# A two-layer kernel on one core: reordering its first stage (loads, weight rooms, log rooms, transposes, exponentials)

## The chip, the cores and the metric

The kernel runs on one core of one Trainium2 chip. The metric is the device time in microseconds (us) from start to end, as the median of three runs: 1117.79 us (1117.60 to 1118.29). Engines are named as in the profile: PE (TensorE), DVE (VectorE), ACT (ScalarE), POOL (GpSimd), SP (SyncE, which here only issues transfers). PEld are PE's weight loads.

## The reference, cut to what matters

The input `x` has 32 images of 32 x 32 positions and 128 channels. Two layers follow, each on a group-normalized copy (32 groups of 4 channels, statistics over an image) and each added to its input:

```
x = x + L0(gn(x), accumulators)      # accumulators: (32, 32, 128, 128), one 128x128 matrix per position
x = x + L1(gn(x), ...)               # attention over the 1024 positions of an image

L0: log_w = log_softmax(log(accumulators), axis=2)        # for each position v,h: over k
    prod  = einsum('vhbk,vhks->vhbs', exp(xs - x_max), exp(log_w - w_max))
    out   = log(prod) + x_max + w_max
L1: A = softmax(5 * (nf W nf^T - max));  h = layernorm(A (x affine_w^T + b));  leaky relu
```

For L0 the maxima cancel: the kernel computes log(sum_k exp(x) w) - log(sum_k w), that is, a matrix product of the exponentials of an image's position with that position's 128 x 128 matrix, the column sums of that matrix, and a difference of two logarithms.

## The kernel before, in words

`X` holds all of `x` on chip: 128 channels (partitions) by 32 images by 1024 positions, float32, 16 MB. The work has two stages. The second (attention, image by image, from about 225 us to the end) isn't touched by the change.

The first stage starts with the loads. SP issues five parameter transfers (L289 to L292), then 16 loads of X of 1 MB (two images each, L294), then 64 loads of weights of 1 MB each (L299). A weight load brings one chunk: the matrices of 16 positions. `Wt` has WS = 4 rooms for chunks; from the fifth load on SP waits until PE is through with the chunk that held the room (`sp.wait_ge(products_ready, ch - WS + 1)`, L298).

While X arrives, DVE takes statistics of each image (`BATCH_NORM_STATS2`, L751, two pieces an image); three images (13, 17, 25) are taken by ACT instead (`statistics`, L515 to L522). The images are gathered in three batches (0 to 11, 12 to 23, 24 to 31). A batch passes `batch_sums`, `batch_squares`, `batch_variances` and `batch_scales` on DVE, with two small products on PE (`sum_groups`, L1161) and two activations on ACT (`roots`, L486 and L488) in between; it ends with the factors RS and NB of its images (L820). ACT then computes the exponentials of the first 128 positions of each image, one activation an image (`exps`, L492): exp(RS x + NB). They go to ET, which has two halves, one for each of two groups of 128 positions (8 chunks).

Then the loop over 64 chunks runs. For a chunk c, each engine does in order:

- PE: `sums(c)` (L1174, column sums of the weights; waits for the load of the chunk and for the logarithms of chunk c-2), `transposes(c-2)` (L1195), `products(c)` (L1184). `products` releases the weight room.
- ACT: four of the 32 exponentials of the next group (L492), then `logs(c)` (L500): the logarithms of products and sums, from PSUM to one of two rooms of `LL`. `logs(c)` waits until the transposes of chunk c-2 have read that room.
- POOL: `difference(c)` (L408): log of products minus log of sums, in place in `LL`.
- DVE: `add_logs(c)` (L850): adds the transposed difference (PSUM, two rooms `TR`) to X, and from the 17th chunk on takes two pieces of statistics of the new X for the second layer (L751, 256 positions a piece).

After the last chunk DVE finishes the statistics, and SP, which waits for the last `add_logs`, starts to spill images; the second stage begins. The order on each engine is that of the code; only semaphores link the engines.

Of the kernel before, what the change touches and what calls it, by code (L numbers as in the profile page):

```python
# [20 lines left out]
LIMIT = 24.0  # L21

KAPPA = LN_EPS**0.5
# [4 lines left out]
CJ = 4  # L28
CP = Q * CJ
NCH = NPOS // CP  # L30
GP = 128
GCH = GP // CP
NGR = NPOS // GP
WS = 4
LOADS = 16
IPL = B // LOADS
PIECES = (2, 4)
# [1 line left out]

BATCHES = ((0, 0, 12), (0, 12, 24), (0, 24, 32), (1, 0, 4), (1, 4, 32))  # L40

BY_ACT = (13, 17, 25)
ACT_UPTO = (0, 2, 3)


TT = NPOS // P
# [18 lines left out]
def build(nc, x, acc, adj_w, aff_w, aff_b, ln_g, ln_b, out, norm_rows, factor_rows):  # L65
    ctx = ExitStack()
    with ctx:
        def sem(name):
            return ctx.enter_context(nc.semaphore(name))

        def sb(name, shape, dt=F32, c=ctx):
            return c.enter_context(nc.sbuf_tensor(name, shape, dt))
# [26 lines left out]
        LL = sb("LL", [P, 2, 2, CJ * C], c=l0)  # L99
        tmp = ExitStack()  # L100
        H = sb("H", [P, P], c=tmp)
        adj_sb = sb("adj_sb", [P, C], c=tmp)
# [66 lines left out]
        stat_steps = sem("stat_steps")  # L169
        stat_sums = sem("stat_sums")  # L170
        stat_roots = sem("stat_roots")
        exps_ready = sem("exps_ready")
        products_ready = sem("products_ready")
        logs_ready = sem("logs_ready")
# [111 lines left out]

        @block.sync
        def _(sp):
            sp.dma_start(adj_sb[:, :], adj_w).then_inc(params_loaded, 16)  # L289
            sp.dma_start(aff_sb[:, :], aff_w).then_inc(params_loaded, 16)  # L290
            for t, v in ((bcol, aff_b), (lbc, ln_b), (gcol, ln_g)):
                sp.dma_start(t[:, :], v.rearrange("(c o) -> c o", o=1)).then_inc(params_loaded, 16)  # L292
# [93 lines left out]
        def _(pool):  # L386
# [18 lines left out]

            def difference(c):
                pool.wait_ge(logs_ready, c + 1)
                pool.tensor_tensor(LL[:, c % 2, 0, :], LL[:, c % 2, 0, :], LL[:, c % 2, 1, :], ALU.subtract)\  # L408
                    .then_inc(diff_ready, 1)

            for c in range(NCH):
# [64 lines left out]

        @block.scalar
        def _(act):
            act.preload_act_table_set("natural_log_exp_and_others")
            act.wait_ge(setup_products, 3)  # L480
            act.activation(squares[:, :], SETUP[:, 2 * C:3 * C], ACT.Square, accum_out=col[:, :]).then_inc(gram_squared, 1)

            def roots(i):
                _, lo, hi = BATCHES[i]
                act.wait_ge(stat_steps, NS * i + 8)
                act.activation(yr[:, lo:hi], vv[:, lo:hi], ACT.Ln).then_inc(stat_roots, 1)  # L486
                act.wait_ge(stat_roots, 2 * i + 1)
                act.activation(yr[:, lo:hi], yr[:, lo:hi], ACT.Exp, scale=-0.5).then_inc(stat_roots, 1)  # L488

            def exps(g, images):  # L490
                for b in images:
                    act.activation(ET[:, g % 2, b, :], X[:, b, g * GP:(g + 1) * GP], ACT.Exp,  # L492
                                   bias=NB[:, b:b + 1], scale=RS[:, b:b + 1]).then_inc(exps_ready, 1)

            def logs(c):
                act.wait_ge(products_ready, c + 1)
                if c >= 2:
                    act.wait_ge(transposed, c - 1)
                u = c % 2
                act.activation(LL[:, u, :, :], PS[:, 2 * u:2 * u + 2, :], ACT.Ln).then_inc(logs_ready, 1)  # L500

            def statistics(j):

# [20 lines left out]


            act.wait_ge(flag_ready, 1)
            for i in range(3):
                if i == 0:
                    statistics(0)
                if i == 1:  # L530
                    statistics(2)
                roots(i)
                if i == 0:
                    statistics(1)
                act.wait_ge(stat_steps, NS * (i + 1))
                exps(0, range(*BATCHES[i][1:]))
            per = B // GCH
            for c in range(NCH):
                g, i = divmod(c, GCH)
                if g + 1 < NGR:  # L540
                    if i == 0 and g:
                        act.wait_ge(products_ready, GCH * g)
                    exps(g + 1, range(i * per, (i + 1) * per))
                logs(c)

            def token_squares(b):
# [186 lines left out]

        @block.vector
        def _(dve):
            dve.wait_ge(params_loaded, 16 * 5)
            dve.wait_ge(consts_made, NCONST)
            dve.tensor_scalar(bB[:, :], ident[:, :], 0.0, bcol[:, :], ALU.mult, ALU.add).then_inc(setup_steps, 1)
            dve.tensor_copy(Whi[:, :], adj_sb[:, :]).then_inc(setup_steps, 1)
            dve.wait_ge(setup_steps, 2)  # L740
            dve.tensor_tensor(Wlo[:, :], adj_sb[:, :], Whi[:, :].bitcast(F32), ALU.subtract).then_inc(setup_steps, 1)
            dve.wait_ge(setup_products, 2)
            dve.tensor_copy(Ac[:, :], SETUP[:, 0:C]).then_inc(setup_steps, 1)
            dve.tensor_scalar(b1[:, :], SETUP[:, C:2 * C], KAPPA, None, ALU.add).then_inc(setup_steps, 1)
            dve.wait_ge(bound_summed, 1)
            dve.tensor_scalar(flag[0:1, 0:1], SETUP[0:1, 3 * C:3 * C + 1], SHARP**4, LIMIT**4, ALU.mult, ALU.is_le)\
                .then_inc(flag_ready, 1)

            def piece(turn, m, b):
                w = NPOS // PIECES[turn]  # L750
# [72 lines left out]
            for i in range(LOADS):  # L823
                dve.wait_ge(image_loaded[i], 16)
                for b in range(i * IPL, (i + 1) * IPL):
                    if b not in BY_ACT:
                        for m in range(PIECES[0]):
                            done = piece(0, m, b)
                if (i + 1) * IPL in [hi for _, _, hi in BATCHES[0:3]]:
                    done.then_inc(stat_pieces, 1)  # L830

                for at, batch in ((5, 0), (11, 1)):
                    if i == at:
                        batch_sums(batch)
                    if i == at + 1:
                        batch_squares(batch)
                    if i == at + 2:
                        batch_variances(batch)
                        batch_scales(batch)
            batch_sums(2)  # L840
            batch_squares(2)
            batch_variances(2)
            batch_scales(2)

            per = NCH // PIECES[1]
            ipc = B // per
            def add_logs(c):
# [5 lines left out]
                if m:  # L853
                    if i == 0:
                        dve.wait_ge(x_added, per * m)
                    for b in range(i * ipc, (i + 1) * ipc):
                        piece(1, m - 1, b)

            for c in range(NCH - 1):
                add_logs(c)  # L860

            def last_pieces(lo, hi):
# [283 lines left out]
        def _(pe):  # L1146
# [42 lines left out]
            def transposes(c):  # L1189
                u = c % 2  # L1190
                pe.wait_ge(diff_ready, c + 1)
                if c >= 2:
                    pe.wait_ge(x_added, c - 1)
                for j in range(CJ):
                    last = pe.transpose(TR[u][:, j * C:(j + 1) * C], LL[:, u, 0, j * C:(j + 1) * C], ident[:, :])  # L1195
# [255 lines left out]
```

## Time and profile before

| what | value |
|---|---|
| median of three runs | 1117.79 us |
| span of the profiled execution | 1118.2 us (its own time by the profile; the three runs are 1117.60 to 1118.29) |
| busy share of the span, PE / DVE / ACT / POOL | 93% / 72% / 82% / 48% |
| first stage: first products start, last products end | 56.98 us, 220.83 us |
| weight loads (64 x 1 MB) from issue to landing, median | 7.5 us |

The span is measured from the first to the last instruction of one execution. A share of busy time is a mean over both stages, which have different limits: for the first stage one has to look at windows and at the timeline. In a timeline row the first number is the start in us, the second the time to the end of the last of `xN` merged instructions; in brackets stands the idle time of the engine before it and what released it. A window row gives for each engine the busy time and the number of instructions, then PE's granted clock, the mean busy share of the 16 transfer engines and the rate.

### The profile page before, as it was taken

How to read it: one execution, taken by the hardware profiler on the slowest of the kernel's cores; microseconds unless marked ns; L12 is line 12 of the kernel's file. 1: busy time of each engine (PE TensorE's matmuls, PEld its weight loads, DVE VectorE, ACT ScalarE, POOL GpSimd, SP SyncE). 2: the span in 40 equal slices, each digit the busy share in tenths (PEclk: the TensorE clock that was granted, in tenths of full speed). 3: DMA queues.
4: the chain of work that ended last, by engine and by line, in shares of the span. 5: the costliest groups of instructions: out<-in, count | busy, mean ns of one | idle time of the engine just before them, and what ended most of it. 6: DMA issues, size and time to landing. Idle time of an engine off the chain costs nothing.

```text
span 1118.2 us, 19802 instructions
## 1 busy us (share of the span) xinstructions
PE 1034.9 (93%) x7144; PEld 784.9 (70%) x7144; DVE 804.3 (72%) x1385; ACT 911.4 (82%) x1703; POOL 536.2 (48%) x267
## 2 busy tenths in 40 slices
PE   1199999968999999999999999999999999999994
PEld 0055555546887877777777777777777788777772
DVE  7723555578777777777777777777777777777776
ACT  1699999538888888888888888888888888888784
POOL 0044455503355555555555555555555555555543
PEclk9999999969999999999999999999999999999998
DMA  8989999730122222222322222223222222222213
GB/s 358 397 330 403 411 404 406 312 151 19 57 77 77 77 76 77 76 76 76 105 104 96 101 107 96 95 80 100 86 77 77 76 76 76 77 77 77 76 57 115
DMA packets 33421, 159.13 MB, mean 142 GB/s; under 512 B 4268, under 2 KB 4904, under 8 KB 23080
## 3 DMA queue, kind: packets, MB, share of 16 engines
q1 hardware_dynamic: 33320, 157.82, 37.1%
q8 instruction: 59, 0.97, 0.4%
q14 instruction: 42, 0.34, 0.1%
HBM read 136.97 MB, written 20.83 MB: 141 GB/s over the span
## 4 chain that ended last, share of the span: by engine, by line
PE 84%; DMA 7%; DVE 4%; ACT 1%; issue 1%; POOL 1%; SPq 1%; POOLq 0%; ACTq 0%; DVEq 0%
PE PS L1207 22%; PE PS L1208 21%; PE PS L1209 21%; PE PS L1225 5%; DMA Wt<-acc 4%; PE PS L1184 4%; PE PS L1174 4%; PE PS L1219 2%; PE PS L1195 2%; DMA X<-x 2%; DVE st L751 2%; PE PS L1213 2%; DMA NU<-factor_rows 0%; SPq L294 0%; PE PS L1240 0%
## 5 line engine op out<-in xcount | busy, mean ns | idle before, releaser
L928 DVE TENSOR_TENSOR Pl<-PS,Ph 128x512 fp32r<-128x512 f32 x512 | 348.1, 690 | 183.6 <-ACT PS L603 178.7
L602 ACT ACTIVATE Ph<-PS 128x512 fp32r<-128x512 f32 x384 | 235.0, 612 | 94.8 <-PE PS L1209 92.1
L603 ACT ACTIVATE PS<-PS 128x512 f32<-128x512 f32 x512 | 305.7, 611 | 7.9 <-PE PS L1209 7.9
L1207 PE MATMUL PS<-Ph,hh 128*128 128x512 f32 x512 | 206.4, 403 | 0.3 <-DVE Pl L928 0.3
L1208 PE MATMUL PS<-Pl,hh 128*128 128x512 f32 x512 | 200.0, 391 | 0.0
L1207 PE MATMUL PS<-uTh,nTh 128*128 128x512 f32 x512 | 199.9, 390 | 0.0
L1209 PE MATMUL PS<-uTh,nTl 128*128 128x512 f32 x512 | 199.6, 390 | 0.0
L1208 PE MATMUL PS<-uTl,nTh 128*128 128x512 f32 x512 | 199.6, 390 | 0.0
L1209 PE MATMUL PS<-Ph,hl 128*128 128x512 f32 x512 | 199.5, 390 | 0.0
L425 POOL TENSOR_TENSOR hl<-X,hh 128x1024 fp32r<-128x1024 f32 (+1 forms) x33 | 77.2, 2339 | 195.4 <-ACT hh L587 169.1
L408 POOL TENSOR_TENSOR LL<-LL 128x512 f32<-128x512 f32 x64 | 82.6, 1290 | 137.5 <-ACT LL L500 137.5
L1207 PEld LDWEIGHTS PS<-Ph,hh 128*128 128x128 f32 x512 | 96.2, 188 | 46.7 <-issue 25.9
L450 POOL TENSOR_TENSOR X<-X 128x1024 f32<-128x1024 f32 x31 | 74.4, 2400 | 102.0 <-DVE X L948 102.0
L850 DVE TENSOR_TENSOR X<-PS,X 128x512 f32<-128x512 f32 x64 | 44.3, 692 | 95.7 <-PE PS L1195 95.7
L1207 PEld LDWEIGHTS PS<-uTh,nTh 128*128 128x128 f32 x512 | 96.2, 188 | 20.8
L1209 PEld LDWEIGHTS PS<-Ph,hl 128*128 128x128 f32 x512 | 96.1, 188 | 20.5
L1209 PEld LDWEIGHTS PS<-uTh,nTl 128*128 128x128 f32 x512 | 96.1, 188 | 20.5
L1208 PEld LDWEIGHTS PS<-uTl,nTh 128*128 128x128 f32 x512 | 96.1, 188 | 20.3
L1208 PEld LDWEIGHTS PS<-Pl,hh 128*128 128x128 f32 x512 | 96.3, 188 | 17.5
L492 ACT ACTIVATE ET<-X,NB,RS 128x128 f32<-128x128 f32 x256 | 104.3, 483 | 1.7 <-DVE NB L820 1.7
L442 POOL TENSOR_TENSOR X<-X 128x1024 f32<-128x1024 f32 (+1 forms) x32 | 76.8, 2401 | 43.5 <-DMA NU<-factor_rows 42.1
L926 DVE CAST Ph<-PS 128x512 fp32r<-128x512 f32 x128 | 87.4, 683 | 3.0 <-ACT PS L603 3.0
(136 smaller groups left out, 1595.5 us busy)
## 6 DMA issues: line engine op xcount, KB each, us to landing
Wt<-acc SPq DMA_DIRECT2D x64, 1024.0 KB, 7.5
out<-X SPq DMA_DIRECT2D x38, 512.0 KB, 2.6
X<-x SPq DMA_DIRECT2D x16, 1024.0 KB, 19.7
SQ<-norm_rows SPq DMA_DIRECT2D x31, 512.0 KB, 3.7
X<-factor_rows SPq DMA_DIRECT2D x31, 512.0 KB, 4.1
NU<-factor_rows SPq DMA_DIRECT2D x31, 512.0 KB, 5.0
X<-out SPq DMA_DIRECT2D x7, 512.0 KB, 5.8
out<-X SPq DMA_DIRECT2D x2, 256.0 KB, 2.4
```

The lines of the kernel that those rows point to most:

```text
L408: pool.tensor_tensor(LL[:, c % 2, 0, :], LL[:, c % 2, 0, :], LL[:, c % 2, 1, :], ALU.subtract)\
L425: return pool.tensor_tensor(hl_.rearrange("p t c -> p (t c)"), hf_, hh_.rearrange("p t c -> p (t c)").bitcast(F32), ALU.subtract)
L442: pool.tensor_tensor(fac_of(b), out_of(b), fac_of(b), ALU.mult).then_inc(output_weighted, 1)
L450: pool.tensor_tensor(xv, xv, out_of(b), ALU.add).then_inc(residual_added, 1)
L492: act.activation(ET[:, g % 2, b, :], X[:, b, g * GP:(g + 1) * GP], ACT.Exp, bias=NB[:, b:b + 1], scale=RS[:, b:b + 1]).then_inc(exps_ready, 1)
L602: act.activation(Ph[:, g % RING, :], sl, ACT.Exp, scale=SHARP)
L603: act.activation(sl, sl, ACT.Exp, scale=SHARP).then_inc(weights_ready, 1)
L926: dve.tensor_copy(Ph[:, r, :], SL[r]).then_inc(weights_cast, 1)
L928: dve.tensor_tensor(Pl[:, r, :], SL[r], Ph[:, r, :].bitcast(F32), ALU.subtract)\
L1207: pe.matmul(out_, lh, rh, start=start, stop=False)
L1208: pe.matmul(out_, lh, rl, start=False, stop=False)
L1209: return pe.matmul(out_, ll, rh, start=False, stop=stop)
```

## The change

- SP issues X first; the five parameter transfers are issued by ACT, ahead of its table load.
- DVE's set-up (three steps on the parameters) moves behind the statistics of the first, second and third load.
- Five weight rooms (WS = 5) and four log rooms (LS = 4). To make space, the builder's scratch for descriptors of dynamic transfers is set to 256.
- Images 21 and 29 move from DVE to ACT (five images by ACT), and ACT's order before the loop is written out.
- In the loop, of each chunk's four exponentials two are scaled by DVE (`normalize`, RS x + NB into ET, four chunks ahead) and ACT then exponentiates both in one activation of 128 x 256 without factors (`shared_exps`).
- PE does `sums(c)`, `products(c)`, and after each odd chunk c the transposes of the chunks c-3 and c-2 together; the last two chunks' transposes follow the loop.

```diff
-WS = 4
+WS = 5
+LS = 4
-BY_ACT = (13, 17, 25)
-ACT_UPTO = (0, 2, 3)
+BY_ACT = (13, 17, 21, 25, 29)
+ACT_UPTO = (0, 3, 5)
+SHARED = 2
 # SP (the five lines of parameters go to the start of ACT's block, as act.dma_start)
-            sp.dma_start(adj_sb[:, :], adj_w).then_inc(params_loaded, 16)
...
 # ACT
+            def shared_exps(g, lo, n):
+                act.wait_ge(normed, n)
+                e = ET[:, g % 2, lo:lo + SHARED, :]
+                act.activation(e, e, ACT.Exp).then_inc(exps_ready, SHARED)
             def logs(c):
                 act.wait_ge(products_ready, c + 1)
-                if c >= 2:
-                    act.wait_ge(transposed, c - 1)
+                if c >= LS:
+                    act.wait_ge(transposed, c - LS + 1)
                 u = c % 2
-                act.activation(LL[:, u, :, :], PS[:, 2 * u:2 * u + 2, :], ACT.Ln).then_inc(logs_ready, 1)
+                act.activation(LL[:, c % LS, :, :], PS[:, 2 * u:2 * u + 2, :], ACT.Ln).then_inc(logs_ready, 1)
-            for i in range(3):
-                if i == 0:
-                    statistics(0)
-                if i == 1:
-                    statistics(2)
-                roots(i)
-                if i == 0:
-                    statistics(1)
-                act.wait_ge(stat_steps, NS * (i + 1))
-                exps(0, range(*BATCHES[i][1:]))
+            statistics(0)
+            roots(0)
+            statistics(1)
+            statistics(2)
+            act.wait_ge(stat_steps, NS)
+            exps(0, range(*BATCHES[0][1:]))
+            roots(1)
+            statistics(3)
+            statistics(4)
+            act.wait_ge(stat_steps, 2 * NS)
+            _, lo, hi = BATCHES[1]
+            exps(0, range(lo, hi - 2))
+            roots(2)
+            exps(0, range(hi - 2, hi))
+            act.wait_ge(stat_steps, 3 * NS)
+            exps(0, range(*BATCHES[2][1:]))
             for c in range(NCH):
...
-                    exps(g + 1, range(i * per, (i + 1) * per))
+                    exps(g + 1, range(i * per, (i + 1) * per - SHARED))
+                    shared_exps(g + 1, (i + 1) * per - SHARED, SHARED * (c + 1))
                 logs(c)
 # DVE
+                if i == 0:
+                    setup_sources()
+                if i == 1:
+                    setup_values()
+                if i == 2:
+                    setup_flag()
...
+            def normalize(c):
+                g, i = divmod(c, GCH)
+                if g + 1 < NGR:
+                    if i == 0 and g:
+                        dve.wait_ge(products_ready, GCH * g)
+                    e = (i + 1) * (B // GCH)
+                    for b in range(e - SHARED, e):
+                        dve.tensor_scalar(ET[:, (g + 1) % 2, b, :], X[:, b, (g + 1) * GP:(g + 2) * GP],
+                                          RS[:, b:b + 1], NB[:, b:b + 1], ALU.mult, ALU.add).then_inc(normed, 1)
+            for c in range(4):
+                normalize(c)
             for c in range(NCH - 1):
+                normalize(c + 4)
                 add_logs(c)
 # PE
-            for c in range(NCH + 2):
-                if c < NCH:
-                    sums(c)
-                if c >= 2:
+            for c in range(NCH):
+                sums(c)
+                products(c)
+                if c % 2 and c >= 3:
+                    transposes(c - 3)
                     transposes(c - 2)
-                if c < NCH:
-                    products(c)
+            transposes(NCH - 2)
+            transposes(NCH - 1)
...
-    nc = bacc.Bacc("TRN2", target_bir_lowering=False, num_devices=1)
+    nc = bacc.Bacc("TRN2", target_bir_lowering=False, num_devices=1, dynamic_dma_scratch_size=256)
```

## Rows read from the trace of the kernel before

**Rows 1.** Windows of loads, gap and loop: columns as told under the table.

```profile
20.00:45.00 25.00, 2.40 (x8) 2.00 (x8) 22.81 (x56) 14.26 (x38) 0.00 (x0) 1.00 1.01 422
54.00:60.00 6.00, 3.11 (x44) 2.00 (x44) 0.00 (x0) 5.48 (x14) 0.00 (x0) 1.00 0.07 25
60.00:218.00 158.00, 154.37 (x2716) 89.83 (x2712) 71.16 (x150) 143.43 (x282) 79.67 (x62) 1.00 0.99 401
```

**Rows 2.** Timeline of PE, two chunks of the loop.

```profile
87.18 1.07 PE L1174 MATMUL PS<-Wt,ones 128*32 128x512 f32 x8 [1.03 <-DMA Wt<-acc]
88.17 0.66 PE L1195 MATMUL PS<-ident,LL 128*128 128x128 f32 x4
88.76 1.11 PE L1184 MATMUL PS<-Wt,ET 128*32 128x128 f32 x32
89.69 1.05 PE L1174 MATMUL PS<-Wt,ones 128*32 128x512 f32 x8
```

**Rows 3.** Timeline of ACT, one chunk of the loop.

```profile
73.81 1.02 ACT L500 ACTIVATE LL<-PS 128x1024 f32<-128x1024 f32 x1
74.73 1.64 ACT L492 ACTIVATE ET<-X,NB,RS 128x128 f32<-128x128 f32 x4
```

**Rows 4.** Timeline from the start to the first products, all engines.

```profile
0.82 0.40 SPq L289 DMA_DIRECT2D adj_sb<-adj_w  x1
...
3.16 17.61 SPq L294 DMA_DIRECT2D X<-x  x16
...
8.62 14.32 DVE L751 BATCH_NORM_STATS2 st<-X 128x6 f32<-128x512 f32 x24
...
28.36 1.04 ACT L515 ACTIVATE ET<-X 128x1024 f32<-128x1024 f32 x1
...
31.24 4.71 ACT L492 ACTIVATE ET<-X,NB,RS 128x128 f32<-128x128 f32 x12
...
43.30 0.15 DVE L803 TENSOR_SCALAR vv<-PS 128x12 f32<-128x12 f32 x1
...
49.54 0.20 DVE L776 TENSOR_REDUCE gsum<-st 128x8 f32<-128x32 f32 x1
...
52.46 0.21 ACT L486 ACTIVATE yr<-vv 128x8 f32<-128x8 f32 x1 [2.95 <-DVE vv L803]
...
53.75 4.72 ACT L492 ACTIVATE ET<-X,NB,RS 128x128 f32<-128x128 f32 x12 [0.84 <-DVE NB L820]
56.98 1.94 PE L1184 MATMUL PS<-Wt,ET 128*32 128x128 f32 x32 [2.89 <-ACT ET L492]
```

**Rows 5.** Timeline from the last sums to the last addition, PE and DVE.

```profile
218.17 1.04 PE L1174 MATMUL PS<-Wt,ones 128*32 128x512 f32 x8
...
219.73 1.10 PE L1184 MATMUL PS<-Wt,ET 128*32 128x128 f32 x32
...
221.57 0.69 DVE L850 TENSOR_TENSOR X<-PS,X 128x512 f32<-128x512 f32 x1 [0.38 <-PE PS L1195]
...
222.18 0.74 DVE L751 BATCH_NORM_STATS2 st<-X 128x6 f32<-128x256 f32 x2
...
224.01 0.69 DVE L850 TENSOR_TENSOR X<-PS,X 128x512 f32<-128x512 f32 x1 [1.09 <-PE PS L1195]
```

**Rows 6.** Groups by line and shape (busy us, mean ns; idle before).

```profile
L408 POOL TENSOR_TENSOR LL<-LL 128x512 f32<-128x512 f32 x64 | 82.6, 1290 | 137.5 <-ACT LL L500 137.5
...
L570 ACT ACTIVATE n2y<-n2a 128x256 f32<-128x256 f32 x2 | 0.8, 416 | 0.1
...
L738 DVE TENSOR_SCALAR bB<-ident,bcol 128x128 f32<-128x128 f32 x1 | 0.3, 286 | 4.8 <-DMA gcol<-ln_g 4.8
```

**Rows 7.** Timeline near the end, POOL and DVE side by side.

```profile
1108.31 2.34 POOL L450 TENSOR_TENSOR X<-X 128x1024 f32<-128x1024 f32 x1
1108.58 2.62 DVE L995 TENSOR_TENSOR X<-X,SQ 128x512 f32<-128x512 f32 x1
...
1112.80 0.69 DVE L1001 TENSOR_TENSOR X<-X 128x512 f32<-128x512 f32 x1
```

More of the change, by code:

```diff
@@ L98, in build @@
         Wt = sb("Wt", [P, WS, CP, C], c=l0)
-        LL = sb("LL", [P, 2, 2, CJ * C], c=l0)
+        LL = sb("LL", [P, LS, 2, CJ * C], c=l0)
         tmp = ExitStack()
@@ L171, in build @@
         stat_roots = sem("stat_roots")
+        normed = sem("normed")
         exps_ready = sem("exps_ready")
@@ L288, in _ @@
         def _(sp):
-            sp.dma_start(adj_sb[:, :], adj_w).then_inc(params_loaded, 16)
-            sp.dma_start(aff_sb[:, :], aff_w).then_inc(params_loaded, 16)
-            for t, v in ((bcol, aff_b), (lbc, ln_b), (gcol, ln_g)):
-                sp.dma_start(t[:, :], v.rearrange("(c o) -> c o", o=1)).then_inc(params_loaded, 16)
             for i in range(LOADS):
@@ L407, in difference @@
                 pool.wait_ge(logs_ready, c + 1)
-                pool.tensor_tensor(LL[:, c % 2, 0, :], LL[:, c % 2, 0, :], LL[:, c % 2, 1, :], ALU.subtract)\
+                v = c % LS
+                pool.tensor_tensor(LL[:, v, 0, :], LL[:, v, 0, :], LL[:, v, 1, :], ALU.subtract)\
                     .then_inc(diff_ready, 1)
@@ L478, in _ @@
         def _(act):
+            act.dma_start(adj_sb[:, :], adj_w).then_inc(params_loaded, 16)
+            act.dma_start(aff_sb[:, :], aff_w).then_inc(params_loaded, 16)
+            for t, v in ((bcol, aff_b), (lbc, ln_b), (gcol, ln_g)):
+                act.dma_start(t[:, :], v.rearrange("(c o) -> c o", o=1)).then_inc(params_loaded, 16)
             act.preload_act_table_set("natural_log_exp_and_others")
@@ L735, in _, with setup_sources, setup_values, setup_flag @@
         def _(dve):
[L736 to L747, printed above, removed]
+            def setup_sources():
+                dve.wait_ge(params_loaded, 16 * 5)
+                dve.wait_ge(consts_made, NCONST)
+                dve.tensor_scalar(bB[:, :], ident[:, :], 0.0, bcol[:, :], ALU.mult, ALU.add).then_inc(setup_steps, 1)
+                dve.tensor_copy(Whi[:, :], adj_sb[:, :]).then_inc(setup_steps, 1)
+                dve.wait_ge(setup_steps, 2)
+                dve.tensor_tensor(Wlo[:, :], adj_sb[:, :], Whi[:, :].bitcast(F32), ALU.subtract).then_inc(setup_steps, 1)
+            def setup_values():
+                dve.wait_ge(setup_products, 2)
+                dve.tensor_copy(Ac[:, :], SETUP[:, 0:C]).then_inc(setup_steps, 1)
+                dve.tensor_scalar(b1[:, :], SETUP[:, C:2 * C], KAPPA, None, ALU.add).then_inc(setup_steps, 1)
+            def setup_flag():
+                dve.wait_ge(bound_summed, 1)
+                dve.tensor_scalar(flag[0:1, 0:1], SETUP[0:1, 3 * C:3 * C + 1], SHARP**4, LIMIT**4, ALU.mult, ALU.is_le)\
+                    .then_inc(flag_ready, 1)
             def piece(turn, m, b):
@@ L1194, in transposes @@
                 for j in range(CJ):
-                    last = pe.transpose(TR[u][:, j * C:(j + 1) * C], LL[:, u, 0, j * C:(j + 1) * C], ident[:, :])
+                    last = pe.transpose(TR[u][:, j * C:(j + 1) * C], LL[:, c % LS, 0, j * C:(j + 1) * C], ident[:, :])
                 last.then_inc(transposed, 1)
-            for c in range(NCH + 2):
-                if c < NCH:
-                    sums(c)
-                if c >= 2:
+            for c in range(NCH):
[3 more added lines that the diff above has]
+                    transposes(c - 3)
                     transposes(c - 2)
-                if c < NCH:
-                    products(c)
+            transposes(NCH - 2)
+            transposes(NCH - 1)
             def three(out_, lh, ll, rh, rl, start=True, stop=True):
```

## The prediction

> **What bounds the kernel now.** I read the chain of waits first: in the first stage it is loads of X, then statistics, then an alternation of PE and weight loads; from about 225 us on it is PE in the attention, which the change leaves as it is. So only the first stage counts, and I took it apart with windows and timelines. The windows [rows 1] show three things. While X and the first weights come, the transfer engines are full and bring 422 GB/s. From 54 to 60 us they bring 25 GB/s: four rooms are full, and the first products have not released one. In the loop (60 to 218 us) the engines count as full again (0.99) but bring only 401 GB/s. A load is 1,048,576 bytes, so 2.485 us at 422 GB/s; the loop's 158 us at 401 GB/s would be 150.1 us at 422, and 7.9 us are lost to that rate.
>
> PE's timeline in the loop [rows 2] gives sums to transposes 0.99, to products 0.59, to the next sums 0.93: 2.51 us a chunk there, 2.48 where no load is late. At 87.18 PE has waited 1.03 for a load; from there on, by the loads' semaphores, nearly every sums starts as its load lands, to the last at 218.17 [rows 5]: 51 chunks in 130.99 us, 2.57 each. PE shows as busy nearly all the time because its pace is so near to that of the loads, yet the loads set it. ACT's pace is as near [rows 3]: logarithms 0.92 to the next start, four exponentials 1.56, together 2.48. Three paces lie within 4%.
>
> **The change part by part.** The sum is made against the profiled span, 1118.2 us, of which 1117.79, the median of the runs, is 0.4 less; the difference is taken off the median.
>
> *Until the first products.* SP's first load of X moves from 3.16 to 0.82 us [rows 4], 2.34 earlier; ACT's five issues (0.4 us each, on an engine that has nothing to do before the set-up) hide ahead of the load of X. DVE keeps pace with the loads: an image costs 2 x 0.60 us (24 pieces in 14.32 [rows 4]), a load of two 2.39 against 2.49 of the transfer. Its six set-up instructions (up to 0.29 each as L738 [rows 6], at most 1.7 in all) now lie between pieces, but image 21 is taken off before the second batch ends. So the variances of the second batch, at 43.30, come 2.34 earlier, at about 41.0. From there ACT is the path, since statistics of two more images now lie on it: roots 0.5; two images 2 x 2.88 (28.36 to 31.24); ten exponentials at 0.393 (12 in 4.72), 3.93; roots of the third batch 0.46; its factors on DVE 0.84, beside which two more exponentials run; then 3.23 from the start of the last exponentials to the first products (53.75 to 56.98). That is 41.0 + 14.7 = 55.7 instead of 56.98. The third batch's own chain (49.54 to 52.46, 2.9 us) starts when the last image by ACT is done, at 47.2, and is ready at 50.1 while ACT arrives at 51.2: not on the path. **Gain 1.3 us**, of the 2.34 that the loads gain.
>
> *Five rooms.* The fifth load goes at once, lands near 56 us (four ended by about 54, 2.3 earlier, plus 2.5) and fills part of the gap. The loop has 59 loads to wait for, not 60: **gain 2.5 us**, as long as loads set the pace.
>
> *The rate in the loop.* A deeper queue can win part of the 7.9 us. A release now also comes sooner after the sums, since no transposes lie between sums and products (0.59). Whether the 401 GB/s come from queues that run short or from slow packets, the rows of before do not tell; at full queues in the loads of X it was 422. Bounds: 0 and 7.9. I take 30%, **gain 2.4 us**, nearer to nothing since the transfer engines show as full already.
>
> *PE.* The same matrix work. Transposes in pairs spare two of the six changes between kinds of product in two chunks. No row shows such a change alone; sums take 0.99 to the next kind and products, with as many columns, 0.93, so I bound it by 0 and 0.1 us a chunk. It counts only as a floor: at an unchanged 2.48 the last products end at 55.7 + 1.9 + 63 x 2.48 = 213.8; at 2.40, 208.8. After the last load lands, sums and products follow without transposes between: 2.66 us (218.17 to 220.83) becomes 2.07. **Gain 0.6 us.**
>
> *ACT and DVE in the loop.* ACT trades two exponentials (0.78) for one of 128 x 256; the row nearest to it, without factors, is 0.416 [rows 6]. About 2.1 us a chunk; no longer close to the bound, and worth nothing by itself. DVE adds two scalings of 128 x 128. The nearest row is L738, 0.286 alone [rows 6], about 0.21 apart in a run; bounds 0.15 and 0.29. DVE's chunk was 0.61 + 0.74 (addition to statistics, statistics [rows 5]) = 1.35, and becomes 1.8 of 2.5. It hides behind the loads, and being four chunks ahead nobody waits for it. Four log rooms remove ACT's wait for transposes, which come two to three chunks later now; cost and gain nothing while ACT has slack. The scratch for descriptors: all large transfers are issued by SP, none by POOL; nothing.
>
> *The tail.* Chunks 60 and 61 are transposed only after the last products. Before, `add_logs(62)` started 0.74 us after the last products (221.57 against 220.83) and the last one at 224.01, 3.18 after. Now DVE has four in a row: the first starts at 0.7 after the last products, each takes 0.61 + 0.74, so the fourth starts at 0.7 + 3 x 1.35 = 4.75. **Loss 1.6 us**; SP's spills and the second layer's statistics hang on it.
>
> Sum: -1.3 - 2.5 - 2.4 - 0.6 + 1.6 = -5.2 us. The loop's last products then end at 220.83 - 6.8 = 214.0, just above PE's floor of 213.8, so the two agree. Span 1113.0, median **1112.6 us**.
>
> **The rivals.**
>
> *A: the scalings hang on POOL.* L995 on DVE, two operands on chip, took 2.62 us instead of 0.69 while POOL's L450 ran [rows 7], and ended 0.55 after it: DVE can be shut out for the length of a POOL instruction. `difference` takes 1.29 us of each 2.5 [rows 6]. If each chunk's pair of scalings waited a whole one, DVE would need 1.8 + 1.29 = 3.1 us a chunk; over the 40 chunks with statistics that is 40 x (3.1 - 2.55) = 22 us, so about 1134 us. It decides from a wait of 0.7 us a chunk on. Against: a scaling that arrives at random meets POOL at work half the time and waits 0.65 on average then, 0.34 a chunk. The Trainium skill, in "SBUF — State Buffer", "Who interferes with whom", says that VectorE's scalings in a two-port mode and GpSimd's instructions exclude each other for a whole instruction, by who starts first. The trace shows such an exclusion for two-operand instructions of DVE, and no scaling beside POOL. Chance 7%.
>
> *B: parameters come late.* They now share the transfer engines with X. If each of the five waits behind a whole load of X (2.49 us), the last lands near 15 us instead of 4.8 [rows 6]; DVE, which needs them at 8 us between the first and second load, stands until then and stays 6 us behind. The first products start at 61.7, the sum becomes -1.3 + 6 - 2.5 - 2.4 - 0.6 + 1.6 = +0.8: 1118.6 us. For it: all was issued by one queue before, so no row shows the sharing. Against: the parameters are issued within the first 3 us, when X has only begun to queue. The Trainium skill, in "DMA: Bandwidth & Descriptors", "Queues, rings and completion order", has each transfer engine take turns between its queues by packets; by that the parameters wait for a turn each, which is this rival if a turn is a whole load's share. No run here shows it yet. Chance 10%.
>
> *C: the rooms help the rate not at all.* The transfer engines already count as full; if packets are slow for reasons of their own, the 2.4 us stay: 1115.0 us. Chance 20%.
>
> *D: the rate is recovered wholly.* Then PE's pace counts: last products at 208.8 if pairs save 0.08 us a chunk, -12.0 + 1.6 = -10.4: 1107.4 us. Chance 13%.
>
> **How the numbers follow.** Forecast 50%, with its own range 1111 to 1114.5. About 0.2%, 2.2 us, is what a measurement of this kernel can tell from no change. Faster by more (below 1115.6): the forecast, D, and two thirds of C: 0.76. Within: the rest of C and most of B: 0.14. Slower (above 1120.0): A and what of B is worse than worked out: 0.10. The range of 8 in 10 is 1107 to 1117: it holds the forecast, C and D (0.83), and leaves out A and B.
>
> **What would show it.** First products at 55.7 (B: beyond 60, with DVE idle near 8 us). Rate from 54 to 60 us well above 25 GB/s. In the loop, loads 2.5 us apart and 407 GB/s or so (C: 401; D: 420, sums no longer starting on landings). Scalings of 0.2 to 0.3 us (A: over 0.9, and DVE full). Last products near 214, last addition 4.7 us after them instead of 3.2. The prediction is wrong if the first products come no earlier, if the attention's length (from the last addition to the end, 894 us) changes, or if DVE or POOL ends the loop's waits.

## The result, and the profile after

The change made the kernel slower by about 0.3%: 1123.88 us median (20 runs, 1120.88 to 1126.21) against 1119.71 for the kernel before in the same comparison (20 runs, 1117.6 to 1125.65), ratio 1.0032 with an interval of 1.0022 to 1.0041. The three runs on which the forecast stood (1117.79) were at the low end of what the kernel before shows. The profiled spans are 1119.8 us after and 1118.2 us before. The time of a run is about 1.8 to 2.0 us above its span.

The windows of the kernel after, against [rows 1]:

```profile
20.00:45.00 25.00, 2.30 (x10) 1.88 (x10) 24.03 (x56) 13.99 (x37) 0.00 (x0) 1.00 1.01 423
54.00:60.00 6.00, 3.06 (x12) 1.21 (x12) 3.19 (x17) 5.90 (x18) 0.00 (x0) 1.00 0.38 157
60.00:218.00 158.00, 149.80 (x2750) 97.05 (x2752) 119.59 (x254) 124.32 (x235) 81.16 (x62) 1.00 0.96 394
```

The fifth room fills part of the gap (157 GB/s instead of 25). The loop's window reads lower (394, not 401): the gap now reaches into it (from 60 to 210 us the rate is 401 GB/s, before 404), and from 213.6 us on the first of the 16 transfer engines has no load left, while the slowest ends the last load at 218.3. The start of the stage and the first products, from the timeline of all engines, against [rows 4]:

```profile
0.82 18.62 SPq L294 DMA_DIRECT2D X<-x  x16
...
2.92 0.64 ACTq L483 DMA_DIRECT2D gcol<-ln_g  x1
...
6.14 2.47 DVE L773 BATCH_NORM_STATS2 st<-X 128x6 f32<-128x512 f32 x4 [6.14 <-DMA X<-x]
...
15.67 0.29 DVE L756 TENSOR_SCALAR bB<-ident,bcol 128x128 f32<-128x128 f32 x1 [7.06 <-DMA gcol<-ln_g]
...
47.06 0.15 DVE L825 TENSOR_SCALAR vv<-PS 128x12 f32<-128x12 f32 x1
...
53.57 3.94 ACT L497 ACTIVATE ET<-X,NB,RS 128x128 f32<-128x128 f32 x10
53.76 0.20 DVE L798 TENSOR_REDUCE gsum<-st 128x8 f32<-128x32 f32 x1 [1.67 <-issue]
...
61.92 1.94 PE L1226 MATMUL PS<-Wt,ET 128*32 128x128 f32 x32 [3.62 <-ACT ET L497]
```

DVE stands for 7.06 us behind its first load of X, and the transfer that it waits for is the last parameter's. In the chain of waits this is the longest single piece of the execution:

```profile
2.92 12.72 DMA gcol<-ln_g
```

The end of the stage, against [rows 5] (timeline of PE and DVE):

```profile
218.37 1.07 PE L1216 MATMUL PS<-Wt,ones 128*32 128x512 f32 x8
...
219.26 1.06 PE L1226 MATMUL PS<-Wt,ET 128*32 128x128 f32 x32
...
220.24 1.09 PE L1237 MATMUL PS<-ident,LL 128*128 128x128 f32 x8
...
220.94 0.69 DVE L889 TENSOR_TENSOR X<-PS,X 128x512 f32<-128x512 f32 x1 [2.33 <-PE PS L1237]
...
224.70 0.68 DVE L889 TENSOR_TENSOR X<-PS,X 128x512 f32<-128x512 f32 x1
```

Put together: the first products come 4.94 us later (61.92 against 56.98); from there to the end of the last products it takes 158.4 us instead of 163.85, 5.46 less; the last addition starts 4.39 us behind them instead of 3.18, 1.21 more; and from its start to the end of the span it is 895.1 us instead of 894.2, 0.9 more. Sum: +1.6 us, the difference of the spans. The medians differ by 4.2 us: the traced run of the kernel after (1121.60 us) is the second fastest of its 20, so the spans show less than half of the loss, and where the rest lies no trace here tells.

### The profile page after: what moved, and what is told of

Same layout as the page of the kernel before. It is cut to its first block, busy times and chain, and to the rows that moved or that the text cites. A ratio compares the mean times of both kernels' runs of the same rounds, so it can differ in the third digit from the quotient of the medians.

```text
span 1119.8 us, 19924 instructions
## 1 busy us (share of the span) xinstructions
PE 1028.8 (92%) x7144; PEld 791.9 (71%) x7144; DVE 852.0 (76%) x1493; ACT 893.6 (80%) x1661; POOL 537.4 (48%) x267
## 4 chain that ended last, share of the span: by engine, by line
PE 80%; DMA 10%; DVE 6%; ACT 2%; issue 1%; POOL 0%; ACTq 0%; SPq 0%; DVEq 0%
PE PS L1250 22%; PE PS L1251 21%; PE PS L1252 21%; DMA Wt<-acc 8%; PE PS L1268 5%; DVE st L773 3%; PE PS L1216 2%; PE PS L1262 2%; PE PS L1226 2%; PE PS L1256 2%; DMA gcol<-ln_g 1%; PE PS L1237 1%; ACT ET L497 1%; DMA NU<-factor_rows 0%; PE PS L1283 0%
## 5 line engine op out<-in xcount | busy, mean ns | idle before, releaser
L510 ACT ACTIVATE LL<-PS 128x1024 f32<-128x1024 f32 x64 | 65.6, 1025 | 35.0 <-PE PS L1226 35.0
L1226 PEld LDWEIGHTS PS<-Wt,ET 128*32 128x32 f32 x2048 | 62.2, 136 | 42.2 <-issue 36.7
```

The lines of the kernel that those rows point to most:

```text
L1226: last = pe.matmul(PS[32 * q:32 * q + 32, 2 * u, j * C:(j + 1) * C], ET[:, g % 2, :, i * CP + q * CJ + j], Wt[:, slot, q * CJ + j, :], sta ...
```

## The experiments

The stages of the main runs, in us of the span (one profiled execution each):

| kernel | first products | last products end | last addition starts | end |
|---|---|---|---|---|
| before | 56.98 | 220.83 | 224.01 | 1118.2 |
| after | 61.92 | 220.31 | 224.70 | 1119.8 |
| parameters behind the first load | 57.97 | 215.93 | 220.32 | 1114.3 |
| the same, four rooms | 58.15 | 219.88 | 224.27 | 1119.0 |
| lighter ScalarE chain | 55.63 | 214.98 | 219.37 | 1113.4 |
| parameters behind X, same places | 53.90 | 211.97 | 216.36 | 1111.5 |

**Are the late parameters the cause?** Theory: each of the five waits a turn behind a load of X on the other queue. Four runs.

The kernel after, with the parameters issued by SP right behind its first load of X:

```
+                if i == 0:
+                    sp.dma_start(adj_sb[:, :], adj_w).then_inc(params_loaded, 16)
...
-            act.dma_start(adj_sb[:, :], adj_w).then_inc(params_loaded, 16)
...
```

> The changed kernel, with the five parameter transfers back on SP's queue, right behind the first load of X (nothing by ACT). Theory L (late parameters: on ACT's queue each took its turn behind a load of X, gcol came at 15.67 us and DVE stood 7.06 us): DVE's idle time before its set-up falls below 1 us, the first products start near 55.7 instead of 61.92, and the kernel ends some 6 us earlier than the changed one: 3 to 5 us below the kernel before. Rival S (ACT's serial chain with two more images is what makes the start late): first products stay beyond 60 and the time above the kernel before.

Measured: 1117.61 us, ratio 0.9976 (0.996 to 0.9992); by the medians 6.3 us under the kernel after. The timeline of DVE has no stall for a parameter any more, only a wait for the second load:

```profile
8.15 0.27 DVE L757 TENSOR_SCALAR bB<-ident,bcol 128x128 f32<-128x128 f32 x1
...
10.37 1.88 DVE L774 BATCH_NORM_STATS2 st<-X 128x6 f32<-128x512 f32 x3 [1.49 <-DMA X<-x]
...
43.11 0.15 DVE L826 TENSOR_SCALAR vv<-PS 128x12 f32<-128x12 f32 x1
```

But the variances of the second batch come at 43.11, not at 41.0: the second load of X now waits for the parameters.

The kernel after, with DVE's set-up steps behind loads 4, 5 and 6 instead of 0, 1 and 2 (the parameters still by ACT):

```
-                if i == 0:
+                if i == 4:
                     setup_sources()
...
```

> The changed kernel with DVE's three set-up steps behind loads 5, 6 and 7 instead of 1, 2 and 3; the parameters stay on ACT's queue and come as late. Theory L: DVE never waits for them (idle before bB under 0.5 us), first products near 56, 3 to 5 us below the kernel before, about as with the parameters behind the first load; the flag comes near 27 us and ACT's first image moves by up to 5 us, without cost. Rival Q (the second queue slows the loads of X themselves, not DVE): first products still near 60. Rival S: still beyond 60.

Measured: 1117.54 us, ratio 0.9967 (0.9951 to 0.9983). The same gain with the parameters as late as ever (they land, by their semaphores, at 5.9 to 15.8 us; the second batch's variances come at 42.93), so it was the waiting that cost, not the landing.

The kernel before with only this part of the change: X first, parameters by ACT, set-up behind loads 0 to 2:

> The kernel before with one part of the change alone: X first, parameters by ACT, DVE's set-up behind the first three loads. Theory L: gcol lands near 15.7 us, DVE stands some 7 us, its statistics end 4 to 5 us later than before (49.5), first products near 61, and with four rooms the loads' gap grows as much: 3 to 5 us above the kernel before. Rival S: no loss, since ACT's chain is the old one; first products at 55 to 57, 0 to 2 us below.

Measured: 1126.35 us, ratio 1.0051 (1.0034 to 1.0069): this part alone makes the kernel before slower by 5.7 us, somewhat more than expected; the first products start at 63.46. DVE's timeline:

```profile
17.19 0.28 DVE L739 TENSOR_SCALAR bB<-ident,bcol 128x128 f32<-128x128 f32 x1 [8.76 <-DMA gcol<-ln_g]
```

In the fourth, the kernel with the parameters behind the first load goes back to four rooms (`WS = 4`), which asks what the fifth is worth once nothing stalls:

> As the run with the parameters behind the first load, but four weight rooms instead of five. If the fifth room is worth one load that goes early: 2.5 us above that run. If it also keeps the transfer engines fuller in the loop (rate 401 in the loop before): 4 to 5 us above. If rooms do nothing: equal within 1 us.

Measured: 1120.95 us, ratio 0.9999 (0.9981 to 1.0017): the fifth room is worth 2.6 us by the ratios, 3.3 by the medians and 4.7 between the two profiled spans. That is at least the one load (2.5); whether fuller engines come on top (406 GB/s against 411 from 60 to 210 us) the intervals don't tell. Without the fifth room loads bound the loop, by the shares of the chain of waits followed back from 216 us to 60:

```profile
by line: DMA Wt<-acc 78.6%; PE PS L1217 11.8%; PE PS L1227 10.4%; issue 0.6%
```

**What are the other parts worth?** All three from the kernel with the parameters behind the first load.

TensorE's order of before (sums, transposes of one chunk, products), four log rooms kept:

```
-                products(c)
-                if c % 2 and c >= 3:
-                    transposes(c - 3)
-                    transposes(c - 2)
+                if c >= 2:
+                    transposes(c - 2)
+                products(c)
```

> From the run with the parameters behind the first load, with TensorE's order of the kernel before (sums, transposes of one chunk, products), the four rooms of logarithms and all else kept. Theory P (pairs give TensorE 2.31 us a chunk instead of 2.48, but loads of 2.563 set the pace): the loop keeps its pace to 0.02 us a load, the end loses the pairs' longer tail (4.39 to about 3.2 us from the last products to the last addition), and the last products come 0.6 us later (transposes ahead of them): 0 to 1.2 us faster. Rival: TensorE at 2.48 with its waits becomes the bound again, and the loop goes back to 2.598 a load: 1 to 2 us slower.

Measured: 1120.94 us, ratio 0.9995 (0.998 to 1.0009). That is about 3 us slower than the two runs below on the same chip, more than the rival's 1 to 2. The timelines of TensorE, first of this run, then of the kernel after:

```profile
101.63 1.04 PE L1217 MATMUL PS<-Wt,ones 128*32 128x512 f32 x8
102.60 0.66 PE L1238 MATMUL PS<-ident,LL 128*128 128x128 f32 x4
103.19 1.11 PE L1227 MATMUL PS<-Wt,ET 128*32 128x128 f32 x32
104.12 1.03 PE L1217 MATMUL PS<-Wt,ones 128*32 128x512 f32 x8
```

```profile
99.06 1.07 PE L1216 MATMUL PS<-Wt,ones 128*32 128x512 f32 x8
99.94 1.06 PE L1226 MATMUL PS<-Wt,ET 128*32 128x128 f32 x32
101.13 1.06 PE L1216 MATMUL PS<-Wt,ones 128*32 128x512 f32 x8
102.01 1.06 PE L1226 MATMUL PS<-Wt,ET 128*32 128x128 f32 x32
103.00 1.09 PE L1237 MATMUL PS<-ident,LL 128*128 128x128 f32 x8
104.02 1.07 PE L1216 MATMUL PS<-Wt,ones 128*32 128x512 f32 x8
```

One by one a chunk takes 2.49 us from sums to sums. In pairs, two chunks take 4.96, of which 0.3 is waiting for a load (from products to sums it is 1.19, against 0.88 from sums to products with as many columns): TensorE needs 4.65, 2.33 a chunk. Against loads 2.56 us apart, 2.49 leaves it less than 0.1 us a chunk to make up for a late one.

That is not the whole reason. In the traced execution of this run (1126.26 us, the longest of its twelve) TensorE waits for no load from 60 to 216 us, but 15 times for VectorE's additions; in the run with pairs it waits for loads alone. The waits of TensorE (us in total, times, longest), first in this run, then in the run with the parameters behind the first load:

```profile
PE PS L1238 <- DVE X L890: 5.2, 15, 0.6
```

```profile
PE PS L1217 <- DMA Wt<-acc: 4.9, 16, 0.6
```

The chain of waits of this run holds no load either, and VectorE has 40% of it; for several chunks on end VectorE works without a gap, at 2.5 to 2.8 us each (shares, then four pieces):

```profile
by line: PE PS L1227 26.7%; DVE ET L882 20.2%; PE PS L1217 18.8%; PE PS L1238 14.5%; DVE X L890 10.4%; DVE st L774 8.9%; issue 0.7%
...
126.08 1.49 DVE ET L882 x2
127.58 0.60 DVE X L890
128.18 0.66 DVE st L774 x2
128.84 1.21 DVE ET L882 x2
```

So part of what the pairs give is room for VectorE, whose scalings are drawn out beside GpSimd (next run). What the pairs are worth without the scalings no run shows.

Without VectorE's scalings (`SHARED = 0`; ScalarE makes all four exponentials):

> From the run with the parameters behind the first load, without VectorE's scalings: ScalarE makes all four exponentials of a chunk itself (4 of 0.39 us and a logarithm of 1.02 us, 2.59 a chunk). If the slowest engine's loads set the pace (2.563 a load), ScalarE is now just at it: 2.59 to 2.62 a load, 1.5 to 3.5 us slower than with the sharing. If the sharing is worth nothing because its scalings wait for GpSimd's differences (1.55 us a pair instead of 0.60): the same time within 0.5 us. If the scalings cost more than they save: faster by up to 1 us.

Measured: 1117.87 us, ratio 0.9969 (0.9954 to 0.9984): no difference. With transposes in pairs, sharing buys nothing while loads set the pace. Its scalings do meet GpSimd, as these lines of the run with the parameters behind the first load show (timeline of both engines):

```profile
128.16 1.55 DVE L882 TENSOR_SCALAR ET<-X,RS,NB 128x128 f32<-128x128 f32 x2
...
128.25 1.39 POOL L414 TENSOR_TENSOR LL<-LL 128x512 f32<-128x512 f32 x1 [1.60 <-ACT LL L511]
...
134.76 0.60 DVE L882 TENSOR_SCALAR ET<-X,RS,NB 128x128 f32<-128x128 f32 x2 [1.52 <-PE PS L1227]
```

A pair takes 0.60 us alone and 1.55 beside a difference; from 60 to 215 us the 102 scalings keep VectorE busy for 55.5 us, 1.09 a pair. In this run, with transposes in pairs, TensorE never waits for VectorE.

The transposes of chunks 60 and 61 behind the products of 62 instead of 63:

> From the run with the parameters behind the first load, with the transposes of chunks 60 and 61 taken behind the products of chunk 62 instead of those of 63, so that only 62 and 63 are left at the end. Theory: of the 4.39 us from the last products to the last add_logs 1.2 go, as four additions on VectorE lay behind each other there and two are left (3.18 in the kernel before): 1.2 us faster. Rival: TensorE waits about 0.7 us for the difference of chunk 61 in the middle and the last products come later by as much: 0.5 us faster or nothing.

Measured: 1117.16 us, ratio 0.9967 (0.9952 to 0.9981): no difference that can be told, as the rival has it. The last addition starts 3.18 us after the last products again, but these end at 217.06 instead of 215.93, as the transposes lie ahead of them. The tail was moved, not shortened.

**Why did the first products still not come at 55.7?** The rows of the run with the parameters behind the first load show VectorE's last group sums at 49.80, 0.08 after ScalarE's last statistics (49.51 and 0.21 long), and ScalarE itself at work without a gap from the roots at 43.29 to the exponentials that the first products wait for. So image 21 goes back to VectorE, and ScalarE makes the first batch's exponentials ahead of image 25's statistics:

```
-BY_ACT = (13, 17, 21, 25, 29)
+BY_ACT = (13, 17, 25, 29)
...
             statistics(1)
-            statistics(2)
             act.wait_ge(stat_steps, NS)
             exps(0, range(*BATCHES[0][1:]))
+            statistics(2)
             roots(1)
             statistics(3)
-            statistics(4)
```

> From the run with the parameters behind the first load of X, with one image's statistics (21) given back to VectorE and ScalarE's order before the first products changed: the exponentials of batch 0 come before the statistics of image 25, and image 29's lie behind the roots of batch 1, before the exponentials of batch 1. Theory S (the shortfall before the first products is ScalarE's chain: roots at 43.3, two images' statistics to 49.7, on which VectorE's last group sums wait 1.65 us): the first products start at about 55.8 us of the span instead of 57.97, the loads of the weights lose about 2 us of idle time behind the fifth room, and the time falls by 1.2 to 2.6 us against the run with the parameters behind the first load (ratio to the kernel before about 0.9955). Rival: the stream of loads has a pace of its own from load 15 of X on, and the earlier products only wait for it: first products earlier, time the same.

Measured: 1115.54 us, ratio 0.9947 (0.9926 to 0.9968). Once more on another chip:

> The kernel with the lighter ScalarE chain once more, unchanged, on the chip of this call, as a measure for the runs with the parameters behind X, which were on another chip. If its ratio (0.9947) is the kernel's, it comes to 0.993 to 0.996 again; if the chips differ, it comes to the 0.998 of the run with the parameters behind X.

Measured: 1115.55 us, ratio 0.9949 (0.9933 to 0.9964). Theory S holds; one image less (3.07 us of ScalarE) brings the first products forward by 2.34:

```profile
48.20 0.19 DVE L798 TENSOR_REDUCE gsum<-st 128x8 f32<-128x32 f32 x1
...
55.63 1.94 PE L1226 MATMUL PS<-Wt,ET 128*32 128x128 f32 x32 [2.90 <-ACT ET L498]
```

What should be left against X alone is the parameters' own transfer time. The next kernel puts them behind all loads of X, with their tiles in the fifth room of the weights:

```
-                if i == 0:
+                if i == LOADS - 1:
                     sp.dma_start(adj_sb[:, :], adj_w).then_inc(params_loaded, 16)
...
+                if ch == WS - 1:
+                    sp.wait_ge(gram_squared, 1)
```

> From the run with the lighter ScalarE chain, with the five parameters' transfers put behind all sixteen loads of X (ahead of the loads of the weights), their working tiles in the fifth room of the weights (load 4 waits for ScalarE's Square), and the set-up steps in the gaps of VectorE's last batch. Theory T (the parameters take about 2 us of the sixteen engines wherever they stand, so they only cost nothing where no load of X comes behind them): the last load of X lands at about 43.6 us instead of 45.5, the first products start at 53.5 to 54 instead of 55.63, the pause of the transfers after the first five loads of the weights shrinks from about 2.7 us to under 1, and the time falls by 1 to 2.2 us against that run (ratio to the kernel before about 0.993). Rival: the earlier loads of X don't come earlier (the parameters cost no transfer time): same time. Rival: the loads of the weights in the loop keep a pace that gives the gain back: products earlier, time the same within 0.5 us.

Measured: 1117.7 us, ratio 0.9984 (0.9972 to 0.9996), slower than the lighter chain. The products came early (54.06, as theory T has it), but the pause only moved: load 4, held back by its room, went out at 54.29, with 107 GB/s from 54 to 56 us. Its twin without the scalings:

> The run with the parameters behind X, without VectorE's scalings (ScalarE makes all four exponentials of a chunk). The run without sharing showed no loss while loads set the pace at 2.565 us; if that holds, this is the same as the run with the parameters behind X within 0.5 us. If ScalarE (2.59 us a chunk by its rows) now becomes the bound because the stream starts with less of a pause, it is 1 to 2 us slower.

Measured: 1117.38 us, ratio 0.9977 (0.9967 to 0.9988): the same again. With the tiles in a log room, so that no load waits:

> From the run with the parameters behind X: their working tiles lie in the fourth room of the logarithms instead of the fifth room of the weights, so that load 4 of the weights no longer waits for ScalarE's Square (in that run at 54.1 us, where the first four loads were done at about 54.5 and the pause had only moved ahead of load 4). Theory T2 (one pause of the transfers is left between X and the loop, and it is what an earlier start of the products gives back): first products again at about 54, no pause ahead of load 4, load 5 lands at 61.5 to 62 instead of 63.90, add_logs(63) 1 to 2 us earlier, the time 1 to 2 us under the run with the parameters behind X and equal to or up to 1 us under the lighter ScalarE chain. Rival: the loads of the weights end at about 212 to 213 us whatever the start (their slowest engine sets the pace): within 0.5 us of the run with the parameters behind X.

Measured: 1118.01 us, ratio 0.9968 (0.9954 to 0.9982). By the medians the rival is met (0.3 us from the run before it), by the ratios theory T2 (1.8 us under it, on another chip); neither can be read from the total. The last addition starts at 218.19, 0.9 to 1.2 earlier than in the two runs of the lighter chain, yet the run is 2.5 us longer than that kernel on the same chip: the loss is in the later stage, which none of this touches. These three kernels keep `bcol` and `col` ahead of `lbc`, and all later tiles lie 8 bytes further on. Two runs settle it: the same kernel with both in the log room, and the lighter chain with nothing but the 8 bytes.

```
-        bcol = sb("bcol", [P, 1])
-        col = sb("col", [P, 1])
...
+        bcol, col = [LL[:, LS - 1, 1, C + 8 * i:C + 8 * i + 1] for i in (0, 1)]
```

> The run with the parameters behind X in a log room, with bcol and col in that room too, so that all later tiles lie where they lie in the lighter ScalarE chain. Theory A (the 8 bytes lengthen the later stage): a step there 26.44 to 26.46 us again, the rest after the last addition 893 to 894.5 us, the first stage still ends 1.2 us earlier, and the time is 0.5 to 1.5 us under the lighter ScalarE chain (ratio 0.9935 to 0.9945). Rival: the longer steps come from the moved set-up instructions themselves (another place of the program, another flow of code): steps 26.52 again and ratio 0.9965 to 0.998.

> The lighter ScalarE chain with nothing changed but that bcol and col (4 bytes a partition each) stand ahead of lbc, so that every later tile lies 8 bytes further on. Theory A: steps of 26.51 to 26.53 us in the later stage, 2 us slower than that kernel (ratio 0.9965 to 0.998). Rival: no change (0.994 to 0.9955).

Measured: 1114.3 us, ratio 0.9941 (0.9923 to 0.9959), and 1117.89 us, ratio 0.9971 (0.9953 to 0.9988). The residual additions mark the steps of the later stage; their groups (min/median/max of one, first and last start) in the lighter chain, with the 8 bytes, and in the same-places kernel:

```profile
L456 POOL TENSOR_TENSOR X<-X x31: 2343/2404/2407, 310.0 to 1103.6; 128x1024 f32<-128x1024 f32 x31
```

```profile
L456 POOL TENSOR_TENSOR X<-X x31: 2337/2397/2414, 311.4 to 1107.1; 128x1024 f32<-128x1024 f32 x31
```

```profile
L452 POOL TENSOR_TENSOR X<-X x31: 2337/2403/2411, 308.6 to 1101.8; 128x1024 f32<-128x1024 f32 x31
```

Thirty steps take 793.6, 795.7 and 793.2 us. In the traces of the three other kernels with the 8 bytes they take 795.3 to 795.9, in all twelve traces without them 793.1 to 794.1. The 8 bytes alone cost the lighter chain 2.3 us by the medians (1116.89 to 1120.15 against 1114.26 to 1116.51 in its two runs). Without them the parameters behind X give the fastest kernel of the study; its variances and first products, and its windows:

```profile
40.92 0.15 DVE L820 TENSOR_SCALAR vv<-PS 128x12 f32<-128x12 f32 x1
...
53.90 1.94 PE L1215 MATMUL PS<-Wt,ET 128*32 128x128 f32 x32 [2.27 <-ACT ET L492]
```

```profile
54.00:60.00 6.00, 6.00 (x118) 4.20 (x122) 0.66 (x3) 4.89 (x12) 1.80 (x2) 1.00 0.89 341
60.00:218.00 158.00, 148.15 (x2697) 95.97 (x2688) 125.25 (x264) 119.56 (x223) 81.92 (x63) 1.00 0.94 388
```

The gap is nearly full (341 GB/s). The loop's window reads 388 because its loads are over by 210. It is 6.6 us faster than the kernel before by the ratio, and 1.2 us under the lighter chain by the medians, a difference within their intervals.

## Why the prediction was wrong

**The step that failed** is "Until the first products", and in it the sentence that ACT's five issues "hide ahead of the load of X". The issues did; their transfers did not. By the parameters' semaphores they landed at 5.1, 6.5, 10.3, 12.9 and 15.6 us, from the second on with a load of X between one and the next (at 9.3, 12.4 and 14.9), against 2.6 to 4.8 us before, when they were issued ahead of X on its own queue. That is rival B in its mechanism, with the chance of 10% that I gave it; undoing either the queue or the wait takes 6.3 us away. That its place fits too (first products forecast at 61.7, measured 61.92) is luck: B put all of its 6 us down to the stall, of which 3.95 reached the products, and left out the 2 us of the next paragraph. Of the 6.8 us between the forecast -5.2 and the +1.6 of the spans, 6.2 lie in this step. What I held against it, that X had only begun to queue, was no reason: its first load alone keeps every engine busy for longer than the parameters' issues are apart. The Trainium skill, in "DMA: Bandwidth & Descriptors", "Queues, rings and completion order", says that a transfer engine takes turns between its queues packet by packet; the landings agree, with a turn as long as a whole load's share.

**The same step was wrong without the stall too.** It took X's head start of 2.34 us as free. The parameters take about 2 us of the transfer engines where they stand ahead of X's last load: the variances of the second batch come at 43.11 with them behind the first load, at 42.93 with them on ACT's queue and the set-up later, and at 40.92 with them behind X. From 41.0 my own 14.7 us to the products gives 55.7; from 43.11 it gives 57.8, and 57.97 was measured. Taken apart, the 61.92 of the kernel after is 3.95 of stall (57.97 without it), 2.34 of ScalarE's chain (55.63 with the lighter one) and 1.73 of transfer time (53.90 with the parameters out of X's way).

**The loop was right in sum, wrong in part.** Five rooms (2.5), the rate (2.4) and the last chunk (0.6) were to bring 5.5 us from the first products to the last; 5.46 was measured. That this is so near is chance: without the stall it is 5.9, in the lighter chain 4.5, with the parameters behind X 5.8. TensorE's pairs, which I gave nothing but the 0.6, count for more. Without the pairs the kernel is back at 0.9995 of the kernel before, without the fifth room at 0.9999, and with both at 0.9976 (0.9969 and 0.9967 without the sharing and with the moved pair, on the chip of the run without pairs). So the gains of the two don't add up: without the fifth room loads bound the loop, and without the pairs TensorE and VectorE do. No run leaves out both, and none leaves out the pairs and the scalings together. The 0.1 us a chunk that I took as the upper bound of the pairs' saving was too small: 2.49 to 2.33 is 0.16.

**The tail** was 1.21 us longer instead of 1.6: the four additions follow at 1.25 us, not 1.35.

**The other rivals.** A was right in its mechanism and wrong in its price: a difference shuts a pair of scalings out, 1.55 us instead of 0.60. The Trainium skill says so of scalings in a two-port mode in "SBUF — State Buffer", "Who interferes with whom", and these rows agree. On average a pair waits 0.49 us (1.09 against 0.60), more than the 0.34 that I worked out and less than the 0.7 from which A decides. VectorE's chunk is then about 2.35 us (1.09, 0.60 for the addition, 0.66 for the statistics), not 1.8; that is enough with transposes in pairs, and not in the run without them. C did not hold: the rate from 60 to 210 us was 404 GB/s before and is 411 without the stall. D did not either: loads come 2.56 us apart, not 2.485. The attention's length, which I named as a sign of error, moved by 0.9 us; one execution each does not tell that from chance.

What stays open is why loads in the loop come 2.56 to 2.6 us apart on average and not 2.485. By the semaphores of the 16 engines, the first and the last engine to finish load 63 are 1.9 us apart in the kernel before and 4.7 in the kernel after. A load has landed only when its slowest engine is through; what slows that one, and whether it sets the pace, no run here tells. Open too is the part of the loss that the traced runs don't show.

## What to carry to other kernels

Moving small transfers to a second queue spares the issuing engine's time but not the transfer engines': against a stream of 1 MB loads each of them waited about one load, so ask when the last one lands and which engine stands there in order. Give a moved transfer its price wherever it goes, and look for the place where nothing waits behind it. When three paces lie within 4%, don't sum the gains of parts: undo each part from the whole, as each may be worth nothing without the others. Price work that moves to another engine beside its neighbours and not alone: a pair of scalings was taken at 0.42 us and costs 1.09.

## What was not expected of the hardware

Eight bytes in the place of every later tile cost the attention 2.1 us in 30 steps (26.45 to 26.52 each) in one pair of kernels that differ in nothing else. The rows of busy time on the page, lighter chain first:

```profile
PE 1027.1 (92%) x7144; PEld 790.1 (71%) x7144; DVE 855.4 (77%) x1495; ACT 890.8 (80%) x1654; POOL 537.7 (48%) x267
```

```profile
PE 1031.3 (92%) x7144; PEld 791.1 (71%) x7144; DVE 854.0 (76%) x1495; ACT 891.2 (80%) x1654; POOL 537.6 (48%) x267
```

TensorE is busy 4.2 us longer for the same 7144 instructions (3.3 against the second run of the lighter chain, 1028.0), the other engines about as long as before. Which tile's place does it was not tried. A shift by itself does not: `asum`, ahead of the same later tiles, is 24 bytes a partition longer in the kernel after and 12 in the lighter chain than in the kernel before, and thirty steps take 793.3, 793.6 and 793.4 us there. The steps are not the only part of the later stage that varies: from the last addition to the end it takes 893.6 to 895.5 us in eleven of the traces without the 8 bytes and 896.0 to 897.9 with them, but 897.5 in the traced execution of the run without pairs (1126.26 us), which doesn't have them. A kernel that changes the size of a small tile may show such a difference in a stage that it doesn't touch; here it hid the gain of the run with the parameters in the log room, and it is part of the time of the two runs before that.
